# LoRA products split into row groups, a second FFN in quads of tiles, and a new order of loads

## What was changed

- SyncE's queue: the first half of the first codes goes ahead of the ids; the third group of codes (`load_q(2)`) goes ahead of `x`, and later groups ahead of their scales and of the identity. The four LoRA gathers on GpSimd wait until the product of the first adapter (`pe_y`) is done; the gather of that adapter does not.
- The last SiLU and product of the first FFN's hidden tiles move one place ahead in the orders of ScalarE and VectorE.
- The second FFN goes in quads of tiles (4, 4 and 3), with gate and up in a bank each; weights are padded from 1376 to 1408 columns. LoRA of gate and up was one 64-row product of 256 columns per tile against a block with zeros; now it is two 16-row products of 128 columns, at rows 0 and 32, into different banks. One ScalarE copy of its input takes the place of two.
- The down products are put in another order at the end: four tiles of them between the last LoRA product of gate and up and the LoRA of down.
- Both products with the smoothing vectors of the third FFN are on VectorE; the one for up was on GpSimd.

```diff
-        t_sb = own("t_sb", [R_ROWS, 2, S], F32, 2 * S * 4)
+        t_sb = own("t_sb", [R_ROWS, S], F32, S * 4)
...
-        PAIR_BANK = (0, 1, 2, 3, 4, 5)
-        assert PAIRS <= len(PAIR_BANK)
+        QUAD_BANK = ((0, 1), (2, 3), (4, 5))
+        assert QUADS <= len(QUAD_BANK)
...
+        def quad(i):
+            return range(4 * i, min(4 * i + 4, FT))
+
+        def quad_psum(i, g):
+            return ps[:, QUAD_BANK[i][g], 0:len(quad(i)) * S].rearrange("p (f s) -> p f s", s=S)
...
-            sp.dma_start(ids_sb[:], ids.to_broadcast([P, 2])).then_inc(ids_in, 16)
             for h in range(2):
                 sp.dma_start(code(0, h, I32), nf_q[0][:, columns(0, h)]).then_inc(first_in[h], 16)
+                if h == 0:
+                    sp.dma_start(ids_sb[:], ids.to_broadcast([P, 2])).then_inc(ids_in, 16)
             load_q(1)
             load_scales(0)
+            load_q(2)
             sp.dma_start(xt[:], x_t.rearrange("k p s -> p k s")).then_inc(x_in, 16)
-            load_q(2)
+            load_q(3)
             load_scales(1)
-            load_q(3)
+            load_q(4)
             sp.dma_start(ident_f[:], ident).then_inc(ident_in, 16)
-            load_q(4)
             load_scales(2)
             load_q(5)
...
             gather(cond_f[:], cond_w, 0, cond_in)
+            pool.wait_ge(pe_y, 1)
             gather(a_f[:], lora_a, 1, a_in)
             gather(ad_f[:], lora_ad, 1, ad_in)
             gather(b_f[:], lora_b, 2, b_in)
...
-            pool.wait_ge(x2_done, 1)
-            pool.tensor_tensor(xsm[:, 1, :], x2b[:], inv_u, ALU.mult).then_inc(xs_u_done, 1)
...
                     silu_h(g - 3)
-                step(2, g)
                 if g == H_BATCHES + 1:
                     silu_h(H_BATCHES - 1)
+                step(2, g)
                 step(3, g)
...
             act_.wait_ge(pe_t, 1)
-            act_.wait_ge(t_zero, 1)
-            for g in range(2):
-                rows_g = slice(g * UP_ROW, (g + 1) * UP_ROW)
-                act_.activation(t_sb[rows_g, g, :], ps[rows_g, T_BANK, 0:S], ACT.Copy, scale=0.5).then_inc(t_done, 1)
-            for i in range(PAIRS):
-                r, fs = frows(pair(i)[-1]), pair(i)
-                act_.wait_ge(pe_pair, i + 1)
-                act_.activation(act_t[0:r, fs[0]:fs[-1] + 1, :], pair_psum(i, 0), ACT.Silu).then_inc(a_silu, 1)
+            act_.activation(t_sb[:], ps[0:R_ROWS, T_BANK, 0:S], ACT.Copy, scale=0.5).then_inc(t_done, 1)
+            for i in range(QUADS):
+                act_.wait_ge(pe_quad, 2 * i + 2)
+                act_.activation(act_t[:, quad(i)[0]:quad(i)[-1] + 1, :], quad_psum(i, 0), ACT.Silu).then_inc(a_silu, 1)
...
-            dve.memset(t_sb[:], 0.0).then_inc(t_zero, 1)
...
                 step(5, g)
-                if g == H_BATCHES + 1:
-                    h_mul(H_BATCHES - 1)
                 step(6, g)
                 step(7, g)
                 if g == LAST - 1:
@@ -427,14 +417,15 @@
                 weights(g)
                 if 0 <= g - 2 < H_BATCHES - 1:
                     h_mul(g - 2)
+                if g == H_BATCHES:
+                    h_mul(H_BATCHES - 1)
             for o in range(1, HK):
                 add_x(o)
 
-            for i in range(PAIRS):
-                r, fs = frows(pair(i)[-1]), pair(i)
-                a = act_t[0:r, fs[0]:fs[-1] + 1, :]
+            for i in range(QUADS):
+                a = act_t[:, quad(i)[0]:quad(i)[-1] + 1, :]
                 dve.wait_ge(a_silu, i + 1)
-                dve.tensor_tensor(a, a, pair_psum(i, 1), ALU.mult).then_inc(a_done, 1)
+                dve.tensor_tensor(a, a, quad_psum(i, 1), ALU.mult).then_inc(a_done, 1)
...
             dve.tensor_tensor(xsm[:, 0, :], x2b[:], inv_g, ALU.mult).then_inc(q_steps, 1)
             quantise(xsm[:, 0, :], 0, q_steps, 1, q_ready)
+            dve.tensor_tensor(xsm[:, 1, :], x2b[:], inv_u, ALU.mult).then_inc(xs_u_done, 1)
             quantise(xsm[:, 1, :], 1, xs_u_done, 1, q_ready)
...
-            def pair_part(i, k):
-                for f in pair(i):
-                    r = frows(f)
+            def quad_part(i, k):
+                for f in quad(i):
                     for g, wt in enumerate((w1g, w1u)):
-                        n = (f % 2 * 2 + g) * S
-                        pe.matmul(ps[0:r, PAIR_BANK[i], n:n + S], wt[:, k, f * P:f * P + r], x1t[:, k, :],
-                                  start=(k == 0 and f == 2 * i and g == 0), stop=False)
+                        n = f % 4 * S
+                        pe.matmul(ps[:, QUAD_BANK[i][g], n:n + S], wt[:, k, f * P:(f + 1) * P], x1t[:, k, :],
+                                  start=(k == 0 and f % 4 == 0), stop=False)
 
             def lora_t(k):
                 return pe.matmul(ps[0:R_ROWS, T_BANK, 0:S], a_f[:, k * R_ROWS:(k + 1) * R_ROWS], x1t[:, k, :],
                                  start=(k == 0), stop=(k == HK - 1))
 
-            def pair_lora(i):
-                for f in pair(i):
-                    r, n = frows(f), f % 2 * 2 * S
-                    mm = pe.matmul(ps[0:r, PAIR_BANK[i], n:n + 2 * S], b_f[:, f * P:f * P + r],
-                                   t_sb[:].rearrange("p g s -> p (g s)"), start=False, stop=(f == pair(i)[-1]))
-                mm.then_inc(pe_pair, 1)
-
-            def all_pairs(k):
+            def quad_lora(i):
+                for f in quad(i):
+                    for g in range(2):
+                        n, rank = f % 4 * S, slice(g * UP_ROW, g * UP_ROW + RANK)
+                        mm = pe.matmul(ps[:, QUAD_BANK[i][g], n:n + S], b_f[rank, f * P:(f + 1) * P], t_sb[rank, :],
+                                       start=False, stop=(f == quad(i)[-1]))
+                        if f == quad(i)[-1]:
+                            mm.then_inc(pe_quad, 1)
...
-            def down_main(i):
-                for f in pair(i):
+            def down_main(fs):
...
             pe.wait_ge(w1d_in, 16 * 3)
-            for i in range(PAIRS):
-                pair_part(i, HK - 1)
+            for i in range(QUADS):
+                quad_part(i, HK - 1)
                 if i == 0:
-                    pe.wait_ge(t_done, 2)
-                pair_lora(i)
+                    pe.wait_ge(t_done, 1)
+                quad_lora(i)
                 if i >= 1:
                     down_lora(i - 1)
-                    if i < PAIRS - 1:
-                        down_main(i - 1)
-
-            down_lora(PAIRS - 1).then_inc(pe_td, 1)
-            down_main(PAIRS - 2)
+                    if i < QUADS - 1:
+                        down_main(quad(i - 1))
+
+            down_main(quad(QUADS - 2))
+            down_lora(QUADS - 1).then_inc(pe_td, 1)
+            down_main(range(4 * (QUADS - 1), FT - 1))
             pe.wait_ge(bd_in, 16)
             pe.wait_ge(td_done, 1)
-            down_main(PAIRS - 1).then_inc(pe_x2, 1)
+            down_main((FT - 1,)).then_inc(pe_x2, 1)
...
-        "w1_g": v["L1_cond_W_gate"].T.reshape(HK, P, F1),
-        "w1_u": v["L1_cond_W_up"].T.reshape(HK, P, F1),
+        "w1_g": np.pad(v["L1_cond_W_gate"].T, ((0, 0), (0, FPAD - F1))).reshape(HK, P, FPAD),
+        "w1_u": np.pad(v["L1_cond_W_up"].T, ((0, 0), (0, FPAD - F1))).reshape(HK, P, FPAD),
```

More of the change, by code:

```diff
@@ L21 @@
 FLAST = F1 - (FT - 1) * P
+FPAD = FT * P
 I1 = 256
@@ L61 @@
 FRONT = 4
-PAIRS = -(-FT // 2)
+QUADS = -(-FT // 4)
 WAIT_FOR_Q, WAIT_FOR_QI = 14, 14
@@ L131, in build @@
         s_dn = consts[:, 1792:1792 + H]
-        w1g = own("w1g", [P, HK, F1], F32, HK * F1 * 4)
-        r_w1u = region(HK * F1 * 4)
-        w1u = at("w1u", r_w1u, [P, HK, F1], F32)
+        w1g = own("w1g", [P, HK, FPAD], F32, HK * FPAD * 4)
+        r_w1u = region(HK * FPAD * 4)
+        w1u = at("w1u", r_w1u, [P, HK, FPAD], F32)
         cond_f = at("cond_f", r_w1u, [P, HK * H], F32)
@@ L138, in build @@
         a_f = own("a_f", [P, HK * R_ROWS], F32, HK * R_ROWS * 4)
-        b_f = own("b_f", [R_ROWS, F1], F32, F1 * 4)
+        b_f = own("b_f", [R_ROWS, FPAD], F32, FPAD * 4)
         ad_f = own("ad_f", [P, FT * RANK], F32, FT * RANK * 4)
-        t_sb = own("t_sb", [R_ROWS, 2, S], F32, 2 * S * 4)
+        t_sb = own("t_sb", [R_ROWS, S], F32, S * 4)
         xt = own("xt", [P, HK, S], F32, HK * S * 4)
@@ L180, in build @@
         h_silu, h_done, x1_done = sem("h_silu"), sem("h_done"), sem("x1_done")
-        t_zero, pe_t, t_done, pe_x1, x1_tok_done = sem("t_zero"), sem("pe_t"), sem("t_done"), sem("pe_x1"), sem("x1_tok_done")
-        pe_pair, a_silu, a_done = sem("pe_pair"), sem("a_silu"), sem("a_done")
+        pe_t, t_done, pe_x1, x1_tok_done = sem("pe_t"), sem("t_done"), sem("pe_x1"), sem("x1_tok_done")
+        pe_quad, a_silu, a_done = sem("pe_quad"), sem("a_silu"), sem("a_done")
         pe_td, td_done, pe_x2, x2_done = sem("pe_td"), sem("td_done"), sem("pe_x2"), sem("x2_done")
@@ L189, in build @@
         stored = sem("stored")
-        def frows(f):
-            return P if f < FT - 1 else FLAST
         def columns(g, h):
@@ L522, in lora_t, with all_quads @@
```

(38 more changed lines are left out.)

## The computation

```python
x = x + L0_ffn(L0_cond(x, W, id0))          # adapter matrix picked by id, then an FFN with NF4 weights
x = x + L1_ffn(L1_cond(x, ..., id1))        # FFN with LoRA on all three weights, then an int8-style FFN

def L1_cond(x, ...):                         # H=512, F=1376, RANK=16, one adapter picked by id1
    gate = x @ W_gate.T + 0.5 * (x @ A_gate.T) @ B_gate.T
    up   = x @ W_up.T   + 0.5 * (x @ A_up.T)   @ B_up.T
    act  = silu(gate) * up
    return act @ W_down.T + 0.5 * (act @ A_down.T) @ B_down.T

def L1_ffn(x, ...):                          # I=256
    x = x.bfloat16()
    qg, sg = dynamic_quant(x * inv_gate)     # row max -> scale -> round -> clip
    qu, su = dynamic_quant(x * inv_up)
    inter = silu(qg @ w_gate.T * sg * s_wgate) * (qu @ w_up.T * su * s_wup)
    qi, si = dynamic_quant(clip(inter, -10, 10).bfloat16() * inv_inter)
    return qi @ w_down.T * si * s_wdown
```

## Baseline

| | before |
|---|---|
| time, median of 3 | 176.27 us (176.05 to 176.56) |
| profiled execution | 175.54 us; span of its slowest core 173.7 us |
| spans of the cores | 160.7, 163.7, 172.9, 171.8, 173.5, 173.5, 173.7, 172.9 us |
| granted TensorE clock, mean | 0.926, 0.905, then 0.822 to 0.827 |
| busy | PE 122.8 us (71%), DVE 92.0 (53%), ACT 91.5 (53%), POOL 13.7 (8%) |

### One profiled run, no edit

How to read it: one execution, slowest core, us unless ns; L and a number is a source line. 1 busy time by engine, 2 the same in 40 slices (tenths; PEclk the granted TensorE clock), 3 DMA queues, 4 the chain that set the end, 5 groups by cost and what they waited for, 6 DMA issues and landing times.

```text
span 173.7 us, 1790 instructions; the slowest of 8 cores (160.7 to 173.7 us)
## 1 busy us (share of the span) xinstructions
PE 122.8 (71%) x708; PEld 105.3 (61%) x708; DVE 92.0 (53%) x153; ACT 91.5 (53%) x114; POOL 13.7 (8%) x17
## 2 busy tenths in 40 slices
PE   0000290699094729586539999999999999997982
PEld 0000290699093739486539999999756664495860
DVE  1053870986999999999999960000010000065231
ACT  2499259999999999999999000000200000121200
POOL 0730000000000000000000039300000000020000
PEclk9999999569969975678865888888888888888888
DMA  3999999999999999999983000000000000000001
GB/s 46 292 290 242 330 367 297 327 319 340 290 345 319 317 330 319 280 378 290 289 279 144 4 0 0 0 4 0 0 0 0 0 4 0 0 0 0 0 0 60
DMA packets 7911, 28.23 MB, mean 163 GB/s; under 512 B 752, under 2 KB 1408, under 8 KB 7392
## 3 DMA queue, kind: packets, MB, share of 16 engines
q1 hardware_dynamic: 7552, 26.48, 48.2%
q0 software_dynamic: 352, 1.66, 3.3%
HBM read 27.87 MB, written 0.26 MB: 162 GB/s over the span
## 4 chain that ended last, share of the span: by engine, by line
PE 42%; ACT 38%; DMA 11%; DVE 4%; SPq 2%; issue 1%; DVEq 0%
ACT ring L324 35%; PE ps L517 14%; DMA ring<-in_nf_q 11%; PE ps L497 8%; PE ps L569 7%; PE ps L527 4%; PE ps L611 3%; PE ps L597 2%; PE ps L562 2%; PE ps L628 1%; ACT ht L330 1%; DVE ring L379 1%; DVE xsm L453 1%; ACT L330 1%; PE ps L605 1%; PE ps L521 1%
## 5 line engine op out<-in xcount | busy, mean ns | idle before, releaser
L324 ACT ACTIVATE ring<-ring 128x1024 f32<-128x1024 int32 (+5 forms) x88 | 81.2, 1015 | 9.8 <-DMA ring<-in_nf_q 9.8
L379 DVE TENSOR_SCALAR ring<-ring 128x1024 f32<-128x1024 int32 (+5 forms) x88 | 52.9, 664 | 17.4 <-ACT ring L324 17.2
L482 PE MATMUL ps<-yt,ring 128*128 128x128 f32 x224 | 34.9, 331 | 21.0 <-DVE ht L402 15.0
L482 PEld LDWEIGHTS ps<-yt,ring 128*128 128x128 f32 x224 | 33.9, 244 | 22.1 <-DVE ring L394 15.9
L497 PE MATMUL ps<-ht,ring 128*128 128x128 f32 x112 | 18.2, 333 | 4.5 <-DVE ht L402 2.7
L497 PEld LDWEIGHTS ps<-ht,ring 128*128 128x128 f32 x112 | 17.2, 244 | 5.2 <-DVE ht L402 3.2
L508 PE MATMUL ps<-xt,cond_f 128*128 128x128 f32 x32 | 5.4, 349 | 20.5 <-DMA xt<-in_x_t 20.5
L517 PE MATMUL ps<-x1t,w1g 128*128 128x128 f32 (+1 forms) x88 | 19.7, 311 | 0.0
L517 PE MATMUL ps<-x1t,w1u 128*128 128x128 f32 (+1 forms) x88 | 19.4, 308 | 0.0
L437 DVE TENSOR_TENSOR act_t<-act_t,ps 128x256 f32<-128x256 f32 (+1 forms) x6 | 2.4, 398 | 30.1 <-ACT act_t L354 30.1
L517 PEld LDWEIGHTS ps<-x1t,w1g 128*128 128x128 f32 (+1 forms) x88 | 16.0, 222 | 3.1 <-issue 3.1
(11 more groups left out here) (55 smaller groups left out, 70.6 us busy)
## 6 DMA issues: line engine op xcount, KB each, us to landing
ring<-in_nf_q SPq DMA_DIRECT2D x10, 1024.0 KB, 20.5
w1g<-in_w_g SPq DMA_DIRECT2D x4, 688.0 KB, 15.4
w1u<-in_w_u SPq DMA_DIRECT2D x4, 688.0 KB, 17.9
w1d<-in_w_d SPq DMA_DIRECT2D x2, 1280.0 KB, 25.5
scale_dn<-in_sc_dn SPq DMA_DIRECT2D x1, 1792.0 KB, 17.4
consts<-in_rows SPq DMA_DIRECT2D x1, 1152.0 KB, 19.2
wqg<-in_wq_gu SPq DMA_DIRECT2D x1, 1024.0 KB, 14.7
scale_gu<-in_sc_gu SPq DMA_DIRECT2D x1, 768.0 KB, 21.4
```

The lines of the kernel that those rows point to most:

```text
L324: act_.activation(code(g, h, written), code(g, h, read), ACT.Copy, scale=a, bias=b).then_inc(step_done[k], 1)
L379: dve.tensor_scalar(code(g, h, written), code(g, h, read), a, b, ALU.mult, ALU.add).then_inc(step_done[k], 1)
L482: mm = pe.matmul(ps[:, GU_BANKS[j % 2], (slot + g) * P:(slot + g + 1) * P], w[:, (2 * k + g) * P:(2 * k + g + 1) * P], yt[:, k, :], start= ...
```

## Timing with the edit

Run time went down by 4.6%.

The changed kernel takes 167.99 us (median of 4 runs, 166.81 to 168.36) against 176.18 us (4 runs, 176.05 to 176.56) before it. The ratio is 0.9535, with a 95% interval of 0.9506 to 0.9564: 8.2 us less.

The account below looks back on a forecast made before the run. Bounds: ScalarE's code chain to about 88 us, full TensorE from 90.5 to 152.6, then the third FFN from engine to engine. Terms 2.3 + 2.3 + 3.0 + 0.7 + 0.4 = 8.7 us take 176.3 to 167.6 us (164.0 to 171.5).

Parts of the forecast that it names:

- Codes earlier by 2.9 us, of which 2.3 count: Front: third codes no longer land behind x and LoRA gathers (0.85 MB, about 2.9 us); less late codes, 2.3 us won.
- The hidden tile earlier, 2.3 us: Before 90.50 us: TensorE's 2.37 us idle goes; next stop, x1's first part, done about 93, not 95.5: 2.3 us.
- LoRA in row groups, 3.0 us: Gate and up LoRA, about 7.05 us: overlapping row groups win 3.5 us, without overlap 1.2; 3.0 taken.
- the stop before the last LoRA of down, 0.7: Stop for SiLU and product before down's last LoRA, now covered by four tiles of down: 0.7 us won.
- Smoothing on VectorE, 0.4 us: Third FFN: smoothing product about 0.6 us, not 1.68; VectorE ready 1.1 us earlier, but TensorE's filling products leave 0.4 us.
- The way to the other side: Denser work drops TensorE's granted clock over 62 us from 0.81 to 0.65, costing about 15 us: 183 us; slower, chance 0.04.

## Review

### Why the prediction was right

The forecast was 167.6 us (164.0 to 171.5), faster; measured were 167.99 us. The sum held, and three of its five terms were off in size, in both directions.

**What made the kernel faster.** Two things carry most of it. One is the order of the loads: on two other chips, where the kernel before took 167.1 and 167.4 us, the kernel with the order alone put back took 161.7 us where the changed one took 157.7, 4.0 us (3.6 by the median span of the faster die). The other is that gate and up LoRA products of 16 rows stand in separate row groups: with 64-row products in their place it took 160.8 us, 3.1 more, and at full clock the second FFN took 23.54 us in place of 21.10, 2.4 more. The earlier place of the last hidden tile is worth 1.3 us at the median (159.1 us), inside the spread. Of the 9.7 us won on those chips these three cover 8.4 if simply added; loads and tile undone together cost 5.0, not 5.3. The rest, about 1.5 us, was never undone alone.

**How the sum came out.** On the chip of the result the span of the slowest core fell by 7.7 us. The first two terms, codes and hidden tile, were to bring 4.6 us and brought 2.85 in that core by the time the LoRA input was ready (122.99 to 120.14 us); the second FFN brought 4.28 for 3.7, and the end 0.58 for 0.4. So that the time came within 0.4 us of the forecast is in part luck: errors of both signs cancel.

**Codes earlier by 2.9 us, of which 2.3 count.** Right in kind; the 2.9 was too small. The third codes came 5.1 us earlier (18.65 against 23.76 us), and the order is worth 4.0 us on the other chips. What counts was nearer the forecast on the chip of the result: ScalarE's chain of code steps ended 2.2 us earlier by the median of the cores, but only 0.9 in the slowest. The step that failed took only the 0.85 MB of x and LoRA gathers to stand before these codes. By the DMA rates per slice, all 16 engines had moved 5.96 MB when these codes landed before (46, 292, 290, 242 and 330 GB/s over slices of 4.34 us, and 2.05 us at 367), and 4.46 MB after (69, 256, 269 and 316 over slices of 4.15 us, and 2.05 us at 334): 1.5 MB less. What the other 0.65 MB are was not isolated; other transfers queued behind took a share in both. The gain is then capped twice, and the first cap was not in the forecast: x now lands behind the codes (20.6 us), and in three cores ScalarE's copy of the first adapter's output, which needs x, comes 0.8 to 1.5 us later than in the slowest one (27.08 to 27.78 against 26.27 us). The second, that DMA is nearly full and late codes would take some back, was named and is in the trace: the last codes land at 87.29 us with ScalarE waiting 2.96 us for them.

**The hidden tile earlier, 2.3 us.** The stop of 2.37 us did go. But the step that took its whole length as won failed: the kernel with the tile alone put back lost 1.3 us. On the chip of the result the trace shows what came in place of the stop: TensorE waits 1.09 us for the first part of x1 and then 1.15 and 0.51 us behind the late last codes, 2.75 in all, and runs at 0.72 of full clock between 99 and 104 us. Where the loads were as before too, so that the codes were not late, the tile cost 1.05 us by the slowest core and 1.9 by the faster die, across two chips, so there the 2.3 may nearly hold; this stays open.

**LoRA in row groups, 3.0 us, and the stop before the last LoRA of down, 0.7.** The rows bear the mechanism out: 16-row instructions take 0.068 us, 64-row ones 0.124, and the 44 of them take 3.6 us in the changed kernel's trace at clock 0.81 (1.29, 1.29 and 1.02) where 22 of twice the columns took 7.04. That is 3.44 us, and the 3.0, set between 3.5 with overlap and 1.2 without, was the term mis-sized. The stop before the last LoRA of down, 0.67 us, is gone from the chain. The whole second FFN became 4.3 us shorter (29.6 to 25.3) against 3.7 forecast. That the overlap, and not the small number of rows, is what makes them cheap was not tested by itself.

**Smoothing on VectorE, 0.4 us.** Right: the product takes 0.69 us in place of 1.68, VectorE is ready 3.49 us after the start of the FFN's output copy in place of 4.48, so 1.0 us earlier, and the filling products let only 0.39 us of it through, by the chain. That it ran slower beside GpSimd's product was read from two traces only.

**The way to the other side** was a drop of the clock over the whole of TensorE's work. It came in small: in the slowest core 0.75 in the stretch from 102 to 120 us, where it was 0.81, but 0.81 from 90 to 101 us, where it was 0.65, and 0.81 in the second FFN as before. The 44 products at 104.46 us took 6.44 us in place of 5.86. The Trainium skill's page "TensorE: Matmul & The Clock Gate", under "Seeing it yourself", names a granted level of 13/16 that holds for a whole die, beside the two of 1.2 and 2.4 GHz. The 0.81 of these stretches agrees with it; that a whole die shares it does not fit the kernel before, where cores 0 and 1 had 1.00 from 101 to 140 us, while cores 2 and 3 of their die had 0.81 in the same stretch.

### What to carry to other kernels

Two products with a small contraction that are padded into one with zeros did better as two, at start rows 32 apart and in different banks, right behind each other: here 0.068 in place of 0.124 us an instruction. The three things were not tried one by one. Order a full queue by who stops first, and then look at the end of the same queue: what was 5.1 us early at the front waited up to 3 us for the last load, behind weights that were first used 40 us later. And do not add the whole length of one of TensorE's stops to a forecast before looking for the next wait behind it: a stop of 2.37 us went, three others of 2.75 us in all came, and undoing that part alone cost 1.3 us.

### What the runs showed of the hardware that was not expected

The same program had quite different clocks on different chips: in the kernel before cores 2 to 7 were granted 0.822 to 0.827 and it took 176.2 us; on one of the other chips 0.87 to 0.92, and 167.1 us. The changed kernel's second FFN ran at 0.81 in all cores of the first chip and took 25.3 us; on another it ran at 1.00 in six cores and took 21.1, and in the slowest core at 0.96 and took 21.8 (115.50 to 137.29 us). Cores of one chip differ as well, with the same program and TensorE busy: in the kernel before two cores had 1.00 from 101 to 140 us and took 24.8 us for the second FFN, the six others 0.81 and 29.6 us. With the loads put back, one die had 0.83 to 0.89 from the first products of the second FFN to its LoRA input and the other 0.93 to 1.00. So the clocks of one core in each of two kernels do not show what a change does to the clock.
